# Turning x2 on TensorE and folding the degree into the LayerNorm in a four-layer graph kernel

**Trace summary.** The page is one execution under the profiler, slowest core; times in us unless marked ns, Lnnn a source line. Parts: engine busy times, 40 slices in busy tenths (PEclk is TensorE's granted clock), DMA queues, the critical chain, the costliest instruction groups (busy, mean ns, idle before and its releaser), DMA issues.

```text
span 133.3 us, 2544 instructions; the slowest of 8 cores (132.2 to 133.3 us)
## 1 busy us (share of the span) xinstructions
PE 118.3 (89%) x866; PEld 111.1 (83%) x866; DVE 107.2 (80%) x320; ACT 86.0 (65%) x165; POOL 92.3 (69%) x115
## 2 busy tenths in 40 slices
PE   7838999997999999999999999999999989699710
PEld 7838899885989999989999999999999978578500
DVE  0478599999999979997277705898998998999981
ACT  4465836675524683829579895399669988695311
POOL 4143173299978998977987799999649693768240
PEclk9995899999999999999999999999999999999995
DMA  4999701785253022000000031024203100000233
GB/s 130 169 284 320 271 9 65 193 175 201 81 155 89 0 98 60 7 0 0 0 5 2 0 107 51 5 79 157 79 0 121 41 0 0 2 0 0 75 107 138
DMA packets 8988, 10.91 MB, mean 82 GB/s; under 512 B 656, under 2 KB 5776, under 8 KB 8976
## 3 DMA queue, kind: packets, MB, share of 16 engines
q1 hardware_dynamic: 8976, 10.76, 26.5%
HBM read 7.61 MB, written 3.15 MB: 81 GB/s over the span
## 4 chain that ended last, share of the span: by engine, by line
PE 42%; DVE 28%; DMA 11%; issue 6%; POOL 6%; ACT 3%; POOLq 1%; SPq 1%; DVEq 0%
PE ps L341 29%; PE ps L472 7%; DMA raw_W<-h_blocks 5%; DMA adj<-in_adjT_dram 4%; POOL small L1248 3%; DVE stats L947 3%; PE ps L544 2%; DVE op_low L920 2%; DVE ps L1039 2%; DMA h_blocks<-raw_W 2%; DVE op_high L875 2%; DVE ps L1046 2%; PE ps L554 1%; DVE raw_C L845 1%; ACT op_high L702 1%
## 5 line engine op out<-in xcount | busy, mean ns | idle before, releaser
L1166 POOL TENSOR_TENSOR rows_low<-cur,rows_high 128x512 fp32r<-128x512 f32 x16 | 19.2, 1198 | 7.2 <-ACT rows_high L651 4.4
L1248 POOL TENSOR_TENSOR small<-small,minus_half 128x2 f32<-128x2 f32 x20 | 14.7, 736 | 11.9 <-DVE small L956 6.4
L920 DVE TENSOR_TENSOR op_low<-ps,op_high 128x512 fp32r<-128x512 f32 x20 | 13.6, 684 | 6.6 <-ACT op_high L702 6.6
L702 ACT ACTIVATE op_high<-ps 128x512 fp32r<-128x512 f32 x20 | 11.7, 593 | 8.9 <-PE ps L341 6.9
L1166 POOL TENSOR_TENSOR op_low<-hid,op_high 128x512 fp32r<-128x512 f32 x12 | 15.5, 1299 | 2.0 <-ACT op_high L664 1.9
L711 ACT ACTIVATE hid<-ps,raw_W 128x256 f32<-128x256 f32 x16 | 6.7, 469 | 7.0 <-PE ps L341 7.0
L664 ACT ACTIVATE op_high<-hid 128x512 fp32r<-128x512 f32 x12 | 7.6, 630 | 4.2 <-DVE hid L989 3.9
L638 ACT ACTIVATE cur<-tmp,small 128x256 f32<-128x256 f32 x16 | 8.8, 600 | 1.9 <-DVE small L965 1.6
L1166 POOL TENSOR_TENSOR aT_low<-adj,aT_high 128x512 fp32r<-128x512 f32 x4 | 6.3, 1564 | 4.4 <-ACT aT_high L646 4.4
L657 ACT ACTIVATE rows_high<-cur 128x512 fp32r<-128x512 f32 x12 | 7.7, 640 | 0.2
L875 DVE TENSOR_SCALAR_CACHE_REDUCE op_high<-adj 128x256 fp32r<-128x256 f32 x8 | 3.0, 414 | 5.7 <-DMA adj<-in_adjT_dram 5.7
(11 more groups left out here) (192 smaller groups left out, 435.6 us busy)
## 6 DMA issues: line engine op xcount, KB each, us to landing
adj<-in_adjT_dram SPq DMA_DIRECT2D x4, 256.0 KB, 6.2
cur<-in_x_dram SPq DMA_DIRECT2D x4, 256.0 KB, 9.0
h_blocks<-raw_W SPq DMA_DIRECT2D x4, 256.0 KB, 2.2
raw_W<-h_blocks SPq DMA_DIRECT2D x4, 256.0 KB, 4.1
blocks<-hid SPq DMA_DIRECT2D x4, 256.0 KB, 2.0
hid<-blocks SPq DMA_DIRECT2D x4, 256.0 KB, 2.8
out_dram<-hid SPq DMA_DIRECT2D x8, 128.0 KB, 1.7
raw_C<-in_C_dram SPq DMA_DIRECT2D x3, 256.0 KB, 9.9
```

Of the source, the lines that this page charges most:

```text
L702: nc.scalar.activation(op[q][0][:, :, :], bank[q][0], ACT.Copy).then_inc(sc_done[q], 1)
L920: nc.vector.tensor_tensor(op[q][1][:, :, :], bank[q][0], f32(op[q][0][:, :, :]), ALU.subtract).then_inc(dv_done[q], 1)
L1166: return nc.gpsimd.tensor_tensor(dst, whole, f32(high), ALU.subtract)
L1248: nc.gpsimd.tensor_tensor(col(q, RS), mv(q)[:, :, 1], minus_half[:, :], ALU.pow)\
```

**Starting point.**

| | before |
|---|---|
| time, median of 3 (lowest to highest) | 135.24 us (134.88 to 135.4) |
| the profiled execution's own time | 135.21 us |
| its span on the slowest core | 133.3 us |
| spans of the 8 cores | 132.2 to 133.3 us |
| PE (TensorE matmul) busy | 118.3 us, 89% |
| DVE (VectorE) busy | 107.2 us, 80% |
| POOL (GpSimd) busy | 92.3 us, 69% |
| ACT (ScalarE) busy | 86.0 us, 65% |
| chain that ended last, by engine | PE 42%, DVE 28%, DMA 11%, issue 6%, POOL 6%, ACT 3% |
| DMA blocks<-hid, hid<-blocks, from issue to landing | 2.0 and 2.8 us (median of 4) |

**Computes.**

```python
# layers 0 and 1: a hypergraph convolution with a hidden width of 512, then three GCN layers
x = _layernorm(x + _L0_gnn_ref(x, adj, ...))
x = _layernorm(x + _L1_gnn_ref(x, adj, ...))
# layer 2
deg = jnp.sum(adj, axis=-1, keepdims=True)
agg = jnp.einsum('bij,bjf->bif', adj, x) / jnp.maximum(deg, EPS)
cat = jnp.concatenate([x, agg], axis=2)
x = _layernorm(x + relu(jnp.einsum('bnf,of->bno', cat, W)))
# layer 3
y = x @ w
s = y @ a
A = s[..., :, None] + s[..., None, :]
A = jnp.tanh(A / 8.0) * 8.0
A = jnp.where(A >= 0, A, 0.1 * A)
A = jnp.exp(A) * A_shape
A = A / jnp.sum(A, axis=-1, keepdims=True)
A = A * jnp.sum(A_shape, axis=-1, keepdims=True)
x = _layernorm(x + A @ x @ w)
```

**Modification.**

- x2 is turned by four 128 by 128 transposes of TensorE into bank 1 (`x2t`), of a copy that ScalarE has multiplied by the clamped degree (`x2s`). The block transposes, their eight DMAs and scratch buffers are gone. The low part `x2Tl` moves from GpSimd to VectorE.
- `P1`, of degree times x2, opens bank 1 and `agg` adds to it there. `P1c` and `u` are gone: t3 is computed times the degree, and the LayerNorm, which does not depend on such a factor but for its epsilon, gets epsilon times the degree squared (`eps3`, ScalarE).
- The centring of WT (`sums2`, `cWT`) is gone.
- `nb1` to `nb3` (shift = -mean times root) move from VectorE to GpSimd, as two small multiplications around the root.
- `leaky` moves from VectorE to ScalarE as a Prelu.
- The products on ones before the first work go from 8 to 10, and 5 more stand behind `K/0`.
- The five order lists are new; lane 2's adjacency is loaded before lane 1's.

```diff
-FIRST_PRODUCTS = 8
+FIRST_PRODUCTS = 10
+IDLE_PRODUCTS = 5
...
-            def wt_sums():
...
-                for k in range(T):
-                    last = nc.tensor.matmul(ps[1][:, 1, F:2 * F], ones[:, :], raw_WT[:, k, :], start=(k == 0),
-                                            stop=(k == T - 1))
...
+            def while_idle():
+
+                work_on_ones(IDLE_PRODUCTS)
...
+            def x2_transposes(q):
+
+                pe.wait_ge(*after("x2s", q))
+                for t in range(T):
+                    for k in range(T):
+                        last = nc.tensor.transpose(x2_turned[q][:, t, k, :], hid[q][:, t, k * P:(k + 1) * P], ident[:, :])
+                last.then_inc(pe_done[q], 1)
...
+            def agg_start(q):
+
+                pe.wait_ge(*after("GTh", q))
+                product(tiles(q, 1), op[q], WT_right, T, F, passes=LEFT_HIGH, start=False, stop=False)\
+                    .then_inc(pe_done[q], 1)
...
             def p1_product(q):
...
-                            last = nc.tensor.matmul(bank[q][0][:, t, :], left[t][i][:, k, :], WTp[j][:, k, :],
-                                                    start=t == 0 and (i, j, k) == (0, 0, 0),
-                                                    stop=t == T - 1 and (i, j, k) == (1, 0, T - 1))
+                            last = nc.tensor.matmul(bank[q][1][:, t, :], left[t][i][:, k, :], WTp[j][:, k, :],
+                                                    start=t == 0 and (i, j, k) == (0, 0, 0), stop=False)
...
-            def p1_copy(q):
-
-                act.wait_ge(*after("P1", q))
-                for t in range(T):
-                    last = nc.scalar.activation(hid[q][:, t, :], bank[q][0][:, t, :], ACT.Identity,
-                                                scale=col(q, RS)[:, t:t + 1])
...
             def x2_turned_high(q):
 
-                act.wait_ge(blocks_back[q], 16)
-                nc.scalar.activation(x2_parts[q][0], x2_home[q], ACT.Copy).then_inc(sc_done[q], 1)
+                act.wait_ge(*after("x2t", q))
+                nc.scalar.activation(x2_T[q][0], x2_turned[q], ACT.Copy).then_inc(sc_done[q], 1)
...
+            def x2_by_degree(q):
+
+                act.wait_ge(*after("x2", q))
+                act.wait_ge(*after("degc", q))
+                for t in range(T):
+                    last = nc.scalar.activation(hid[q][:, t, :], cur[q][:, t, :], ACT.Identity,
+                                                scale=col(q, DEGC)[:, t:t + 1])
...
+            def leaky(q):
+
+                act.wait_ge(*after("tanh", q))
+                nc.scalar.activation(hid[q][:, 0:T, :], hid[q][:, 0:T, :], ACT.Prelu, alpha=0.1).then_inc(sc_done[q], 1)
...
-            def x2_blocks(q):
-
-                own(q, "t2")
-                nc.vector.transpose(turned[q].rearrange("p (s c b) -> p s c b", s=S, b=B),
...
+            def x2_turned_low(q):
+
+                dve.wait_ge(*after("x2Th", q))
+                nc.vector.tensor_tensor(x2_T[q][1], x2_turned[q], f32(x2_T[q][0]), ALU.subtract)\
+                    .then_inc(dv_done[q], 1)
...
-            def mean_aggregate(q):
-
-                own(q, "rdeg")
                 dve.wait_ge(*after("agg", q))
-                dve.wait_ge(*after("P1c", q))
-                for t in range(T):
-                    last = nc.vector.scalar_tensor_tensor(bank[q][1][:, t, :], bank[q][1][:, t, :],
-                                                          col(q, RDEG)[:, t:t + 1], hid[q][:, t, :], ALU.mult, ALU.add)
...
-                own(q, "u")
-                nc.vector.scalar_tensor_tensor(bank[q][1], bank[q][1], 0.0, cur[q][:, :, :],
+                nc.vector.scalar_tensor_tensor(bank[q][1], bank[q][1], 0.0, hid[q][:, 0:T, :],
                                                ALU.max, ALU.add).then_inc(dv_done[q], 1)
...
                 def step(q):
                     pool.wait_ge(*after(aggr, q))
+                    if aggr in ("aggr1", "aggr2", "aggr3"):
+                        nc.gpsimd.tensor_tensor(col(q, NB), mv(q)[:, :, 0], minus_one[:, :], ALU.mult)
                     nc.gpsimd.tensor_tensor(col(q, RS), mv(q)[:, :, 1], minus_half[:, :], ALU.pow)\
                         .then_inc(gp_done[q], 1)
+                return step
+
+            def shift(n):
+
+                def step(q):
+                    own(q, f"rs{n}")
+                    nc.gpsimd.tensor_tensor(col(q, NB), col(q, NB), col(q, RS), ALU.mult).then_inc(gp_done[q], 1)
                 return step
```

More of the change, by code:

```diff
@@ L21 @@
+import math
 from contextlib import ExitStack
@@ L47 @@
 """
 ORDER_PE = """
[L49 to L53, removed]
@@ L54 @@
-    o3/3 s_row/0 GTa/1 GT/1 P1/2 agga/2 agg/2 agga/1 P1/1 agg/1 GTa/3 GT/3 Ra/0 s_row/2 agga/3 R/0 P1/3 agg/3
-    s_row/1 Oa/0 O1/0 O0/0 Ra/2 R/2 Oa/2 s_row/3 Ra/1 R/1 O1/2 O0/2 Oa/1 O1/1 O0/1 Ra/3 R/3 Oa/3 O1/3 O0/3
+    Ka/0 K/0 ones Ka/2 K/2 Z/0 Ka/1 K/1 U1a/0 U1/0 U0/0 sums hT0/0 Ka/3 K/3 Z/2 sumsT Z/1 U1a/2 U1a/1 U1/1 U0/1 U1/2 U0/2
+    hT0/1 Z/3 Pa/0 Pm/0 Pb/0 hT0/2 U1a/3 U1/3 U0/3 ya/0 y/0 Pa/1 Pm/1 Pb/1 Pa/2 hT0/3 Pm/2 Pb/2 Z1a/0 Z1/0 ya/1
+    X1a/0 X1/0 ya/2 y/2 Pa/3 y/1 S2a/0 S2/0 Pm/3 Pb/3 X2a/0 X2/0 Z1a/2 Z1/2 vT Z1a/1 Z1/1 X1a/2 X1/2 ya/3 y/3 X1a/1
@@ L56 @@
+    X1/1 S2a/2 S2/2 S3a/0 X2a/2 S3/0 X2/2 S2a/1 S2/1 Z1a/3 Z1/3 o3a/0 S3a/2 S3/2 X2a/1 X2/1 o3/0 X1a/3 X1/3 o3a/2
+    S3a/1 S3/1 o3/2 S2a/3 S2/3 GTa/0 x2t/0 GT/0 o3a/1 o3/1 X2a/3 X2/3 P1/0 agga/0 agg/0 S3a/3 S3/3 GTa/2 x2t/2 GT/2
+    o3a/3 s_row/0 o3/3 GTa/1 x2t/1 GT/1 P1/2 agga/2 agg/2 P1/1 GTa/3 x2t/3 GT/3 agga/1 agg/1 s_row/2 Ra/0 R/0 P1/3
+    agga/3 agg/3 s_row/1 Oa/0 O1/0 Ra/2 R/2 O0/0 s_row/3 Oa/2 O1/2 O0/2 Ra/1 R/1 Oa/1 O1/1 O0/1 Ra/3 R/3 Oa/3 O1/3
+    O0/3
 """
 ORDER_SC = """
-    xh/0 BHl/0 aTh/1 Kh/0 BHl/1 W1h BHl/2 Zh/0 Kh/1 Kh/2 xh/2 aTh/0 h1/0 xh/1 BHl/3 Zh/2 h0/0 hTh0/0 Zh/1 aTh/3 xh/3
@@ L59 @@
[L59 to L63, removed]
@@ L65 @@
+    x2h/0 x2s/0 S2h/3 S3h/1 eps3/0 x2Th/0 GTh/0 x2/2 x2h/2 x2s/2 X2f/3 X2h/3 x2/1 x2h/1 x2s/1 S3h/3 eps3/2 x2Th/2
+    GTh/2 eps3/1 x3/0 tanh/0 x2Th/1 GTh/1 leaky/0 x3h/0 exp/0 x2/3 x2h/3 x2s/3 eps3/3 Ah/0 x2Th/3 GTh/3 x3/2 tanh/2
+    leaky/2 Rh/0 x3h/2 exp/2 x3/1 Ah/2 tanh/1 leaky/1 x3h/1 exp/1 Rh/2 x3/3 Ah/1 tanh/3 leaky/3 x3h/3 exp/3 Rh/1
+    Ah/3 Rh/3 out0/2 out0/0 out0/1 out0/3
 """
 ORDER_DV = """
-    HT/0 Be/0 BHh/0 HT/1 Be/1 BHh/1 HT/2 dmax/0 drec/0 Dn/0 Kl/0 Be/2 BHh/2 W1l gh Zl/0 HT/3 dmax/2 drec/2 Dn/2
@@ L68 @@
[L68 to L77, removed]
@@ new lines @@
+    aggr1/2 t1/1 bn1/1 aggr1/1 S2l/0 va V/3 vrow Z1l/2 Z1l/1 t1/3 bn1/3 aggr1/3 S2l/2 S2l/1 S3l/0 Z1l/3 S3l/2 degc/0
+    t2/0 bn2/0 aggr2/0 degc/2 t2/2 bn2/2 aggr2/2 S3l/1 S2l/3 GTl/0 x2Tl/0 degc/1 t2/1 vsum rdeg/0 bn2/1 aggr2/1 t3/0
+    bn3/0 aggr3/0 vc sv/0 S3l/3 rdeg/2 GTl/2 x2Tl/2 degc/3 t2/3 bn2/3 aggr2/3 rdeg/1 GTl/1 x2Tl/1 A/0 t3/2 bn3/2
+    sv/2 aggr3/2 GTl/3 x2Tl/3 t3/1 bn3/1 aggr3/1 rdeg/3 sv/1 Rl/0 A/2 t3/3 bn3/3 aggr3/3 sv/3 A/1 Rl/2 qinv1/0
+    qinv0/0 q1/0 q0/0 t4_1/0 t4_0/0 bn4_1/0 bn4_0/0 aggr4/0 qinv1/2 qinv0/2 q1/2 q0/2 t4_1/2 t4_0/2 A/3 Rl/1 bn4_1/2
@@ L87 @@
+    x1b/0 x1l/3 X2l/2 x1b/2 WTl x1b/1 X2l/1 rs2/0 nb2/0 X1l/3 wl x2l/0 rs2/2 x1b/3 nb2/2 x2l/2 rs2/1 nb2/1 X2l/3
+    rs3/0 nb3/0 s8/0 x2l/1 rs2/3 nb2/3 x3l/0 x2l/3 rs3/2 nb3/2 s8/2 Al/0 rs3/1 nb3/1 s8/1 x3l/2 Al/2 rs3/3 nb3/3
+    s8/3 x3l/1 Al/1 x3l/3 Al/3 rs4/2 rs4/0 rs4/1 rs4/3
 """
@@ L132, in graph_layers @@
         small = per_lane(lambda q: sb(f"small{q}", [P, 64]))
-        all_stats = [sb(f"stats_{n}", [P, LANES, T, 9]) for n in range(3)]
+        all_stats = [sb(f"stats_{n}", [P, LANES, T, 9]) for n in range(4)]
         bc = per_lane(lambda q: pair(f"inv_count{q}", [P, T]))
@@ L151, in graph_layers @@
         minus_half = sb("minus_half", [P, T])
+        minus_one = sb("minus_one", [P, T])
         zeros = sb("zeros", [P, T, 2])
@@ L234, in graph_layers @@
         raw_w = sb("raw_w", [P, T, F])[:, :, :]
-        HIDDEN, HALVED, WHOLE = range(3)
+        HIDDEN, HALVED, WHOLE, SCALED = range(4)
         eps_sum = {HIDDEN: FH * EPS_LN, HALVED: F * EPS_LN / 4, WHOLE: F * EPS_LN}
@@ L356, in start @@
                     if name == "X1" and q in (0, 1):
-                        for bank_read in ((centred, bb_set) if q == 0 else (wt_centred, v_laid)):
+                        for bank_read in ((centred, bb_set) if q == 0 else (v_laid,)):
                             pe.wait_ge(bank_read, 1)
@@ L533, in o3_end, with agg_end @@
                 product(banks(q)[:1], aT[q], rows[q], T, F + 2).then_inc(pe_done[q], 1)
+            def x2_transposes(q):
[4 more added lines that the diff above has]
+                last.then_inc(pe_done[q], 1)
+            WT_right = [v[:, T:2 * T, :] for v in WTp]
+            def agg_start(q):
+                pe.wait_ge(*after("GTh", q))
+                product(tiles(q, 1), op[q], WT_right, T, F, passes=LEFT_HIGH, start=False, stop=False)\
+                    .then_inc(pe_done[q], 1)
+            def agg_end(q):
```

(71 more changed lines are left out.)

74 lines of the change are left out of this document (26 added, 48 removed).

**Forecast.** TensorE, with VectorE beside it from 95 us, then the last lane's chain were taken to bound the kernel; -1.75 - 1.0 - 1.5 - 0.3 + 0.9 = -3.65 us gave 131.6 us, range 129.4 to 134.0 us.

**After the run.** Run time went down by 3.4%.

| | before | after |
|---|---|---|
| time, median of 4 | 135.32 us | 130.56 us (130.25 to 131.16) |
| ratio, 95% interval | | 0.9658 (0.9622 to 0.9693) |
| the profiled execution's own time | 135.21 us | 130.62 us |
| span of its slowest core | 133.3 us | 128.8 us |
| DVE busy | 107.2 us | 93.6 us |

What follows compares the result with a forecast made beforehand.

Steps and rivals of the forecast that it cites:

- What bounds the kernel: Where the change acts: TensorE full from 60 to 80 us, nearly so with VectorE from 95; then the last lane's chain.
- The copy and the joining: Last lane, between product and t3: copy of 0.85 us and joining of 0.90 us fall away, 1.75 us saved.
- The front of the product: Last lane, ahead of the product: shorter low part on VectorE, no HBM trip, scaling and transposes added; 1.0 us saved.
- The transposes: On TensorE: sixteen transposes add 1.8 us, dropped sums over WT save 0.9 us; 0.9 us more work.
- The lighter VectorE: From 95 us on: VectorE no longer queues the lanes' steps behind each other; some 1.5 us saved.
- The clock gap: At the start: filling the clock gap saves 0.3 us.
- ScalarE as the way to a slower kernel: ScalarE's added scaling and leaky step keep TensorE waiting, 136.3 us; chance of slower by over 0.5%: 0.07.

**Why the prediction was right in its time and wrong in its parts.**

The forecast was 131.6 us, between 129.4 and 134.0 us; the kernel takes 130.56 us. The range held and the direction was right, but the sum of -3.65 us came out near the measured -4.76 us with one term priced by the wrong rule, one too small and one source of time without a term. That the sum is near is in part luck. Point by point:

- **What bounds the kernel.** I said that TensorE is full in the middle and that the last lane's chain sets the end behind it: the traces agree. From 60 to 80 us VectorE's busy time fell from 11.04 to 7.70 us with no effect. Behind 106 us the kernel before took 27.3 us for 14.6 us of products, the changed one 22.8 us for 12.8 us.
- **The copy and the joining, 1.75 us.** Right in size. In the kernel before, 1.9 us pass between the last lane's last product and its t3; after, almost nothing. With both put back and x2 still turned by TensorE, the kernel took 132.87 us, which by the ratios is 1.6 us more than the changed kernel (0.5 to 2.7 us). Two thirds of that run's longer span were lost before 106 us, so the size agrees, but it isn't the last lane alone that paid, as the prediction had it.
- **The front of the product, 1.0 us.** Only read from the traces: from the third layer's input sum t2 of the last lane to its product P1 it was 12.4 us (96.70 to 109.12 us) and became 10.6 us (95.04 to 105.62 us), so 1.8 us. TensorE stood idle for 0.64 us in front of this product before; after, the product's last operand was ready at 104.7 us and TensorE still had others to do. No run isolates the term. The Trainium skill, on the page "TensorE: Matmul & The Clock Gate", Part 4, says that a transpose of TensorE turns a full 128 by 128 block at once but leaves it in PSUM, so that a copy has to follow. The trace agrees: 0.45 us for four, then 0.60 us for ScalarE's high part, which reads PSUM and stands here for that copy.
- **The transposes, 0.9 us more work.** Right: the counted products rose from 106.9 to 107.7 us.
- **"The lighter VectorE ... should give some 1.5 us more."** This is the step that was wrong in kind: I priced VectorE by its queue of work from 95 us on. With the shifts alone put back on it the kernel lost 2.7 us, with leaky alone 4.1 us, though the two add only 0.33 and about 0.7 us of work a piece, and in the leaky run VectorE was no busier from 106 to 122 us than in the changed kernel (14.62 and 14.64 us). What the runs showed in its place is that the place of a step counts. A step that waits for another engine stops the whole list behind it: VectorE idled 2.2 us in front of three shifts between 42 and 60 us. A step of another lane delays the last lane: leaky, put back between its statistics and their aggregate, moved that aggregate from 110.22 to 111.93 us. It ran there for 1.16 us instead of 0.69 us beside a GpSimd operation, while on ScalarE it took 0.63 us wherever it stood. And TensorE, idle more often in that run, lost its full clock near the end on six of eight cores: two cores with the same work ahead at 106 us, one with the fall and one without, ended 1.3 us apart. In the change itself the leaky step between statistics and aggregate was worth 0.7 us (2.22 us from t3 to the aggregate before, 1.54 us after).
- **The clock gap, 0.3 us.** Too small by a factor of three: with 8 products on ones instead of 15 the clock of the slowest core averaged 0.63 and 0.80 in the two halves of the stretch from 6 to 18 us, and the kernel lost 0.9 us (0.2 to 1.6 us).
- **The new order of the first layer** had no term. TensorE was 2.1 us ahead at 42 us; about 1.0 us of that goes back to the products on ones. That such a lead is kept is shown by the run without those products: 1.0 us behind at 42 us, 1.1 us behind at the end. How much of the rest the order gives wasn't isolated: with only the new start in the old kernel TensorE was 2.9 us ahead at 42 us, but then waited where the new order meets the old one, and the kernel was 3.3% slower than before.
- **ScalarE as the way to a slower kernel (136.3 us)** didn't come. Its work in the stretch from 95 to 110 us rose from 12.69 to 13.42 us, and TensorE was busy for all 15.00 us of it.

**The main cause of the gain.** The main cause is the shorter way of the last lane from its last product to the aggregate of its statistics, 2.6 us; the second is that its last product comes 2.2 us earlier. In the traces its last product ends at 108.6 instead of 110.8 us; t3 starts 4.05 us earlier, as the copy on ScalarE and the joining on VectorE (1.9 us) are gone; its aggregate starts 4.7 us earlier, as the leaky step of another lane (0.7 us) no longer stands in front of it; and the span ends 4.5 us earlier. The largest single part is the copy and the joining, which the single bank made needless: 1.9 us by the traces, 1.6 us by the run that puts them back. Of the earlier products, those on ones at the start are worth 0.9 us; what the new order, the shifts on GpSimd and the shorter front of the product add to that is not split. The division of the last lane's way is read from the traces of the two kernels and not shown by a run of its own.

The parts measured one by one (0.9 us for the products on ones, 1.6 us for the copy and the joining, 2.7 us for the shifts, 4.1 us for leaky) make 9.3 us, twice the gain. Each was put back into lists made for its absence, and 1.3 us of the last figure is a fall of the clock that neither the kernel before nor the changed one has behind 106 us while TensorE has work. So none of these figures is the share of its part. All old steps in the new order, put in by my choice of places, took 142.95 us: that order without the new steps is no gain.

**What to carry to other kernels.**

Where the engines run fixed lists, price a step on an engine that isn't the bottleneck by what stands behind it, not by its own length: ask what it waits for and whose statistics or evacuation comes next in that list. Move steps that wait for another engine to the engine that they wait for (the shift to GpSimd, behind its own root; leaky to ScalarE, behind its own tanh). And after adding or removing a step, retune the lists before judging: with two copies in other places, one of them begun 2.9 us after its product, the same steps took 137.4 us instead of 132.9 us.

**What the runs showed of the hardware.**

- **VectorE beside GpSimd.** The leaky step, with both inputs in SBUF, took 0.65 to 0.69 us with GpSimd's large operations idle and 1.16 us when it started 0.68 us into one of 1.29 us. All eight cores of that run showed 1.15 or 1.16 us at this place. In the kernel before it took 0.88 us when it started 0.96 us into one. Both times it ended 0.5 to 0.6 us after the GpSimd operation had ended. t3, of the same size but with one input in PSUM, took 0.70 us even where it lay wholly inside a GpSimd operation (in the kernel after from 89.32 us, beside one from 89.08 to 90.36 us). That both share a way to SBUF is not shown by these runs alone; the Trainium skill states it, on the page "GPSIMD Engine Reference", section 1 (Specifications): its SBUF interfaces are shared with VectorE, with contention for VectorE instructions that have two inputs in SBUF. The trace agrees.
- **Simple arithmetic on ScalarE.** The leaky step took 0.63 us there (632 to 635 ns in all four lanes), a little less than the 0.65 to 0.69 us that it took on VectorE with GpSimd's large operations idle. The Trainium skill, on the page "Trainium Architecture — The Big Picture", in its table of the five engines, lists simple arithmetic as something that ScalarE isn't for, since VectorE is faster per element. For this form the measurement says otherwise.
- **The clock.** On the slowest core, where TensorE was busy 4.10 and then 4.19 of 6 us, the granted clock averaged 0.63 in the second of these stretches and 0.80 in the next. Where it was busy 4.11 and then 5.54 us, it stayed at 1.00, also through the next stretch, in which TensorE was idle for 0.9 us. With fewer products at the start, five cores had a clock row of 1.00 from 6 to 18 us and yet took 0.63 us for two products that took 0.40 us in the changed kernel: the time of the products tells what the clock row can miss. Near the end, with leaky on VectorE, TensorE had idled for 1.11 and 1.28 us between its products when the clock of one core fell to 0.50; the same products then took 0.63 instead of 0.40 us a pair. Another core idled as long and kept its clock.
